# An eight-core decoder layer: a second block convolved before the decays, sums fetched later, unit-matrix products left out

## The diff under test

The projection and convolution of x block 1 (index 3 of `proj` and `conv`) go ahead of the pipeline, on TensorE, ScalarE and VectorE; in the first turn `gate(0)` takes the projection's place and is dropped from the turn's end. The third sums (`cums_in(2)`) are fetched one turn later. Weight splits 3 and 4 move: on ScalarE to before the pipeline and into turn -1, on VectorE split 3 goes to the middle of turn 0. The clear of `units[2]` goes ahead of the first difference on GpSimd, and the masking of the B-C products into the first turn. In the quantized stage the broadcast factors and transposes get banks of their own, some waits are loosened, and all calls of `keep_clock` are gone.

```diff
-        SM_BANK, SR_BANK, WSC_BANK, IDLE_BANK = (0, 1, 2, 2), (3, 4, 6, 6), 7, 5
-        TURN_BANK = {"w": (0, 1, 2, 3), "x": (4, 0, 1, 2)}
-        QM_BANK = (6, 7, 3, 4)
+        SM_BANK, SR_BANK, WSC_BANK = (0, 1, 2, 5), (3, 4, 6, 6), 7
+        TURN_BANK = {"w": (0, 1, 2, 5), "x": (3, 4, 0, 1)}
+        QM_BANK = (6, 7, 2, 5)
...
-                if i == -1:
+                if i == 0:
                     sp.wait_ge(subd, 2)
                     cums_in(2)
...
+            cleared(2)
             difference(0)
-            cleared(2)
...
-            conv_out(2)
+            conv_in(3)
             act.wait_ge(bt, 1)
             nc.scalar.activation(btok[:], ...)
+            conv_out(2)
+            win_split(3)
+            conv_out(3)
...
-                if c < NX:
+                if i == -1:
+                    win_split(4)
+                elif c < NX:
                     conv_in(c + 2)
                     conv_out(c + 2)
-                if i == 0:
-                    win_split(3)
-                    win_split(4)
...
             conv(2)
-            (masking of the B-C products into gm32, goff, g64)
+            conv(3)
+            def mix_masks(): (the same masking)
...
+                if i == 0:
+                    win_split(3)
+                if n == 0:
+                    mix_masks()
+                if 0 <= n < NX:
+                    state(n, 0)
+                if 2 <= c < NX:
+                    conv(c + 2)
                 if n == 0:
                     mask(n)
-                if 0 <= n < NX:
-                    state(n, 0)
-                if c < NX:
-                    conv(c + 2)
                 if i == 0:
-                    win_split(3)
                     win_split(4)
...
-                    dve.wait_ge(sbp, 2 * KD * lin + (KD if k >= 2 else k + 1))
+                    dve.wait_ge(sbp, 2 * KD * lin + k + 1)
...
             proj(2)
+            proj(3)
...
-                if c < NX:
+                if i == -1:
+                    gate(0)
+                elif c < NX:
                     proj(c + 2)
...
-                if 0 <= n < NX - 1:
+                if 1 <= n < NX - 1:
                     gate(n)
...
-            keep_clock(4)
...
-                    if what == "w" and t == 3:
-                        pe.wait_ge(xsi, lin + 1)
-                    if t and what == "x":
-                        pe.wait_ge(qc, PARTS * lin + t)
+                    if t >= 2 and what == "x":
+                        pe.wait_ge(qc, t - 1)
...
-                keep_clock(2 if lin else 6)
...
-                if lin == 0:
-                    keep_clock(6)
...
-                keep_clock(16 if lin else 4)
...
-            keep_clock(4, 2)
```

More of the change, by code:

```diff
@@ L914, in _, with mix_masks @@
             conv(2)
[L916 to L925, removed]
+            conv(3)
+            def mix_masks():
+                dve.wait_ge(gp, 1)
+                dve.wait_ge(s_const, CONSTS)
+                g = ps[:, 7, :].rearrange("p (x t) -> p x t", x=TT)
+                for j in range(NB):
+                    r = slice(j * BL, (j + 1) * BL)
+                    nc.vector.tensor_tensor(gm32[r], g[r, :, r], tri[r].unsqueeze(1).to_broadcast([BL, TT, BL]), ALU.mult)
+                for c in range(2):
+                    o = c * CHUNK + BL
+                    nc.vector.tensor_scalar(goff[:, :, c, :], g[:, :, o:o + BL], first[:, c:c + 1], None, ALU.mult)
+                nc.vector.tensor_copy(g64, g[0:CHUNK, :, CHUNK:]).then_inc(gmr, 1)
             def mask(n):
@@ L1127, in _ @@
                 for k in range(n):
-                    dve.wait_ge(sbp, 2 * KD * lin + (KD if k >= 2 else k + 1))
+                    dve.wait_ge(sbp, 2 * KD * lin + k + 1)
                     c = slice(k * P, (k + 1) * P)
-                    ins = nc.vector.tensor_tensor(wn[:, :, c], wn[:, :, c], ps[:, SM_BANK[k], k // 3 * P:(k // 3 + 1) * P].unsqueeze(1
+                    ins = nc.vector.tensor_tensor(wn[:, :, c], wn[:, :, c], ps[:, SM_BANK[k], 0:P].unsqueeze(1
                                                                                   ).to_broadcast([P, TT, P]), ALU.mult)
@@ L1509, in _ @@
                 for k in range(n):
-                    over(ps[:, SM_BANK[k], k // 3 * P:(k // 3 + 1) * P], sm, k).then_inc(sbp, 1)
+                    over(ps[:, SM_BANK[k], 0:P], sm, k).then_inc(sbp, 1)
                 pe.wait_ge(sbr, 2 * lin + 2)
```

## The computation

```python
def layer(x):                                    # x: 4 x 512 x 512 float32
    x = x + state_space(layernorm(x))            # below
    x = x + quantized_experts(layernorm(x), fside, ctx)  # two SmoothQuant int8 linears, silu(gate) * up
    x = x + moe(layernorm(x))                    # 8 dense experts of 1024, top-p weights
    return x

def state_space(u):                              # 64 heads of 16, state 128
    gate, xBC, dt = split(u @ in_proj_w.T)
    xBC = silu(causal_conv4(xBC))                # x: 8 blocks of 128 channels; B, C: one each
    dt = softplus(dt + dt_bias)
    y = ssd(x * dt, dt * -exp(A_log), B, C) + D * x   # decays are exp of differences of running sums
    hg = y * silu(gate)
    return rmsnorm(hg) * norm_w @ out_proj_w.T
```

## The kernel as it stood

| | us |
|---|---|
| median of 3 runs | 520.61 |
| lowest, highest | 496.56, 522.11 |
| profiled execution, own time | 496.11 |
| its span, slowest core (core 7) | 494.6 |
| spans of the eight cores | 489.3 to 494.6 |
| TensorE busy | 444.4 (90%) |
| VectorE busy | 335.4 (68%) |
| ScalarE busy | 242.7 (49%) |
| GpSimd busy | 88.5 (18%) |

### One profiled run, no edit

The page is one execution under the profiler, slowest core; times in us unless marked ns, Lnnn a source line. Parts: engine busy times, 40 slices in busy tenths (PEclk is TensorE's granted clock), DMA queues, the critical chain, the costliest instruction groups (busy, mean ns, idle before and its releaser), DMA issues.

```text
span 494.6 us, 9509 instructions; the slowest of 8 cores (489.3 to 494.6 us)
## 1 busy us (share of the span) xinstructions
PE 444.4 (90%) x3320; PEld 306.0 (62%) x3320; DVE 335.4 (68%) x512; ACT 242.7 (49%) x325; POOL 88.5 (18%) x100
## 2 busy tenths in 40 slices
PE   0787979999999968746999999999999999999997
PEld 0554647666665535322787785876858768587683
DVE  2685578888888887787287687483883847838231
ACT  1564673665673431833467366363663626636020
POOL 5336333544542003010800000000000000000000
PEclk9996996999999986797899999999999999999999
DMA  6966627354347961110587558477484783843001
GB/s 125 292 186 166 157 63 172 94 157 126 103 91 204 304 207 42 44 42 1 155 254 235 181 182 267 143 218 242 134 256 146 231 258 129 254 133 125 2 1 42
DMA packets 59775, 76.23 MB, mean 154 GB/s; under 512 B 6544, under 2 KB 43920, under 8 KB 59344
## 3 DMA queue, kind: packets, MB, share of 16 engines
q1 hardware_dynamic: 58576, 75.51, 51.7%
q10 hardware_dynamic: 1152, 0.12, 0.2%
HBM read 70.50 MB, written 0.92 MB: 144 GB/s over the span
## 4 chain that ended last, share of the span: by engine, by line
PE 65%; DVE 12%; issue 7%; ACT 5%; DMA 5%; POOL 2%; SPq 1%; DVEq 1%; POOLq 0%; ACTq 0%
PE ps L1303 18%; PE ps L1305 18%; PE ps L1304 18%; PE ps L1456 3%; DMA spread_c<-in_upT 2%; DMA spread_c<-cums 1%; DMA cums<-worka 1%; PE ps L1443 1%; PE ps L1440 1%; PE ps L1548 1%; SPq L484 1%; PE ps L1428 1%; DVE win L940 1%; DVE win L862 1%; DVE cacc L888 1%
## 5 line engine op out<-in xcount | busy, mean ns | idle before, releaser
L1303 PE MATMUL ps<-bT,win 128*128 128x256 bf16 x256 | 70.1, 274 | 0.1
L1304 PE MATMUL ps<-cT,win 128*128 128x256 bf16 x256 | 70.1, 274 | 0.0
L1305 PE MATMUL ps<-bT,win 128*128 128x256 bf16 x256 | 70.1, 274 | 0.0
L1304 PE MATMUL ps<-cT,worka 128*128 128x256 bf16 x256 | 69.8, 273 | 0.0
L1305 PE MATMUL ps<-bT,workb 128*128 128x256 bf16 x256 | 69.8, 273 | 0.0
L1303 PE MATMUL ps<-bT,worka 128*128 128x256 bf16 x256 | 69.8, 273 | 0.0
L1283 DVE TENSOR_TENSOR gs<-cacc,ps 128x512 f32<-128x512 f32 x32 | 21.9, 683 | 56.6 <-ACT cacc L823 56.3
L823 ACT ACTIVATE cacc<-ps 128x512 f32<-128x512 f32 x32 | 18.8, 588 | 64.0 <-PE ps L1305 64.0
L815 ACT ACTIVATE xn<-gs 128x512 bf16<-128x512 f32 x32 | 20.1, 630 | 59.0 <-DVE gs L1283 56.7
L1286 DVE TENSOR_TENSOR spread_c<-gs,xn 128x512 bf16<-128x512 f32 x32 | 22.7, 708 | 27.0 <-ACT xn L815 27.0
L1266 DVE TENSOR_TENSOR workb<-room,worka 128x1024 bf16<-128x1024 f32 x32 | 37.4, 1221 | 2.8 <-ACT worka L647 2.8
(11 more groups left out here) (274 smaller groups left out, 978.9 us busy)
## 6 DMA issues: line engine op xcount, KB each, us to landing
room<-in_downT SPq DMA_DIRECT2D x32, 512.0 KB, 5.0
room<-in_gateT SPq DMA_DIRECT2D x30, 512.0 KB, 5.0
room<-in_upT SPq DMA_DIRECT2D x30, 512.0 KB, 5.3
room<-in_winT SPq DMA_DIRECT2D x4, 1024.0 KB, 14.7
spread_c<-cums SPq DMA_DIRECT2D x16, 256.0 KB, 5.1
room<-decays SPq DMA_DIRECT2D x64, 64.0 KB, 2.4
et<-spread SPq DMA_DIRECT2D x8, 448.0 KB
wst<-in_woutT SPq DMA_DIRECT2D x8, 256.0 KB, 6.2
```

The lines of the kernel that those rows point to most:

```text
L1303: nc.tensor.matmul(dst, wh, mh, start=first, stop=False)
L1304: nc.tensor.matmul(dst, wh, ml, start=False, stop=False)
L1305: return nc.tensor.matmul(dst, wl, mh, start=False, stop=last)
```

## Expected

Bound by GpSimd, DMA queue and VectorE chains up to 80 us, TensorE from 80 to 160 and behind 240 us, short VectorE and ScalarE steps between; 496 - 8 + 2 = 490 us, range 483 to 496.

## On the chip

Change in run time: -1.1%.

The changed kernel took 490.97 us (median of 10 runs, 489.01 to 491.91). The comparison with the kernel before gives a ratio of 0.9885, interval 0.9862 to 0.9907: 1.2% faster. The 521 us among the runs of before belong to disturbed runs, which the comparison leaves out; the number to set beside 491 is its undisturbed 496 to 497.

A forecast was written before the change was run, and what follows sets the result against it.

The forecast's parts named there:

- the first block products start 5 us sooner: First stage: first mask ready about 5 us earlier with third sums behind the placed decays, so block products start 5 us sooner.
- fills an idle stretch: First stage: second projection and convolution (x block 1) fill an idle stretch; no gain of their own was given.
- 2 of 10 us were taken off: First stage: of 5 us, 3 us and about 2 us of clock, 10 in all, 8 survive, as DMA landings stay.
- the splits give five more microseconds: First stage: VectorE splits no longer delay TensorE's factors at 72.58 us; some 3 us idling and about 2 us clock saved.
- the slow clock costs 3 us behind: Quantized stage and expert start: without unit-matrix products, slow quantized products and a slow expert start cost 3 us.
- the looser waits give back 1: Back of the kernel: loosened bank waits give back 1 us of the 3 us lost, net +2 us.
- The slower side: Late third sums delay third difference some 6 us, back's clock costs 6 us more: about 502 us; slower by over 2% 0.05.

## Review

### Why the time came out at 491 us

The forecast was 490 us from the undisturbed 496, as 8 us won in the first stage and 2 us lost behind it. Measured: ratio 0.9885, 491 us. The total came out and the way to it did not. The step that failed is that the first block products start 5 us sooner once the DMA queue is free: they started 2.2 us sooner. And the move that carries the gain, x block 1 convolved early, stood in the sum at nothing, as one that fills an idle stretch. That the total fits is in part luck: 2 of 10 us were taken off because the DMA landings stay, while what ate them was mostly other engines, and on the median core the traces show 5.5 us won and 2.1 lost, on the slowest 6.9 and 1.1.

**Main cause.** The gain is the first stage's, up to 80 us, and it hangs on x block 1 being convolved ahead of the decays. With everything of the change but that block moved (and the first mask ahead of its convolution again), the kernel took 496.71 us, ratio 1.0006: the whole gain was gone. (Of the 5.5 us won at the end of the stage 1.0 was left, and the back, slower by 2.1 us, used it up.) With the block early, TensorE transposes it at 46.04 us instead of 52.81 on the slowest core (median of the eight: 45.9 instead of 50.0), and its projection fills a stretch in which TensorE idled: from 34 to 48 us TensorE is busy for 12.3 us instead of 10.0 on that core. Part of what putting the block back costs is a collision between VectorE and GpSimd that it brings to all eight cores (up to 2 us), and no run separates the two.

**The clock is not shown to be part of this gain.** On the slowest core the granted clock from 34 to 48 us rose from 0.76 to 1.00, between the two levels of 1.2 and 2.4 GHz (0.50 and 1.00 of full speed). The median of the eight cores rose only from 0.88 to 0.96, and with the block put back one core had 1.00 there and still reached its first block products at 63.57 us. In the changed kernel the clock of four cores fell to 0.50 at 44 to 46 us, during or after waits of 2.5, 2.6, 4.3 and 1.2 us of TensorE for GpSimd. The Trainium skill, "TensorE: Matmul & The Clock Gate", Part 1, says that the default state is throttled and activity releases it; the falls behind these waits agree, but another core kept 1.00 behind a wait of 1.9 us, so the length of the wait alone does not tell which core falls.

**That the block products start some 5 us sooner failed.** They started 2.2 us sooner (median core; 3.0 on the slowest). Fetching the third sums later did free the DMA queue by 5.1 us, and putting them back moved the products by 2.5 us. But the forecast took the DMA for the only wait there. It was the last wait of all eight cores before the change, and of none after it. On three cores TensorE then waited 2.15 us for GpSimd's end factors (the block times its decays to the ends of the chunks), held up by VectorE's split (3.11 us for 1.06); on one for VectorE's scaling of block 1; on four it had no wait over 0.3 us in the 8 us ahead of the products, and worked through what stands in front of them, the gate projection among it, at a granted clock of 0.77 to 0.84, where it had been 0.99 to 1.00 on all eight. With the split moved behind, GpSimd took 1.06 us on all cores, the products started 1.2 us sooner, and the time stayed (490.99 us, ratio 0.9887). What the slow clock costs there was not measured alone.

**That the splits give five more microseconds, 3 of idling and 2 of clock, came true as far as the second block.** From the first to the second block's products the time fell from 19.1 to 13.6 us; with the splits alone put back it was 19.3 again. At the end of the stage the same splits were worth 1.8 us only, because in the next turn VectorE is the late engine: that turn takes 14.7 us instead of 13.5, and VectorE idles for 0.7 us of it instead of 3.3 (slowest core). VectorE's `workb<-workb,et` took 1.99 us there beside GpSimd's difference, against 0.55 us when alone; the kernel before has this hold-up too (2.03 us), where VectorE had time to spare. The forecast had no such loss in its sum. It said 8 us for the stage; the traces show 5.5 (median core) to 6.9 (slowest). By the time of the kernel with the first stage alone changed, ratio 0.9834 (0.9800 to 0.9869), it is about 8 us; the time is that of the slowest of eight cores, which reach the first block products up to 4.5 us apart, and which of these sizes is the better one stays open.

**That the slow clock costs 3 us behind, of which the looser waits give back 1, is right in its sum of 2 and wrong in its parts.** The quantized stage, where slow products were expected to cost, takes 56.8 us in both kernels, as its chain is VectorE and ScalarE steps. The whole loss, 1.8 us, is at the start of the experts: on the slowest core the transposes ahead of them take 1.94 us instead of 1.15, and the expert products run at half clock for about 2.9 us instead of 1.2. Taking the unit-matrix products out of the kernel before made it 0.5% slower (1.0046, interval 1.0023 to 1.0069). Keeping them, with the rest of the back as before, gave the ratio 0.9834 against the changed kernel's 0.9885, 0.5% less, with intervals that just touch. The looser waits and new banks gave 0.3 us at most.

**The slower side rested on a misreading.** The forecast feared that the late third sums would hold up the third difference. A group of sums serves two blocks, so the third group feeds the fifth difference, which GpSimd begins at 83.77 us, 30 us after the sums' issue at 53.59. The third difference began at 55.09 us, 5.8 us earlier than before the change (60.86).

### What to carry to other kernels

When several moves serve one stage, undo each alone before you add up their prices: here the late sums, the early splits and the early block were worth 1.6, 1.8 and 4.4 us at the end of the stage (each to about 1 us, the scatter between executions), 7.8 together, where all of them gave 5.5. When a wait is taken away, read from the other engines' rows when the next input would have been ready, and stop the gain there; and read more cores than the slowest, as here three kinds of hold-up stood on eight cores. Products that only keep TensorE's clock are worth their place in front of a long stretch that TensorE sets (here 1.8 us), and worth next to nothing (0.3 us) inside a chain of small VectorE and ScalarE steps; they were only taken out all together, and the two prices are read from where the time was lost.

### What the runs showed of the hardware

VectorE and GpSimd hold each other up for most of an instruction. GpSimd's 1.06 us instruction took 3.11 us when it started 0.1 us behind a 2.3 us VectorE split with two operands in SBUF; a 0.55 us VectorE addition took 1.99 us beside a 2.38 us GpSimd subtraction; the second split took 3.24 us for 2.28 beside GpSimd's third difference. VectorE instructions that read one operand from PSUM, such as the convolution's (2.44 us for three, alone or beside GpSimd), were not touched. The Trainium skill, "SBUF — State Buffer", "SBUF: two separate sides", describes an exclusive lock on a port pair that the two share, taken by a VectorE instruction with two operands in SBUF against a GpSimd one that reads SBUF; "the other fully blocks". The trace agrees: the held instructions end 0.91, 0.42 and 2.15 us after the holder's end, nearly their own 1.06, 0.55 and 2.28 us. Whether it happens is a matter of tenths of a microsecond: on core 0 of the changed kernel the same GpSimd instruction started 0.1 us ahead of the split and took 1.06 us, and the split took 3.11 us instead of 2.3.
